# A four-layer gated cross-attention block on one Trainium2 core: another order for the setup, the last layer's steps and its tail

### Which function is being tuned?

```python
x = x + tanh(g_xattn[l]) * xattn_l(layernorm(x), ctx)      # l = 0, 1, 2, 3
x = x + tanh(g_ffn[l]) * ffn_l(layernorm(x))
# l = 0, 1: 16 heads of 64; l = 2: 4 heads of 32; l = 3: 16 heads of 8
# layer 3, attention
q, k, v = x @ w_q + b_q, context @ w_k + b_k, context @ w_v + b_v
scores = einsum('bqhd,bkhd->bhqk', q, k) * scale
out = einsum('bhqk,bkhd->bqhd', softmax(scores, -1), v).reshape(B, Lq, D) @ w_o + b_o
# layer 3, feed-forward
x_prev = concatenate([zeros((B, 1, C)), x[:, :-1, :]], axis=1)
xr, xk = mu_r * x + (1 - mu_r) * x_prev, mu_k * x + (1 - mu_k) * x_prev
ffn = sigmoid(xr @ W_r.T) * (square(relu(xk @ W_k.T)) @ W_v.T)
```

### What was edited?

In the setup the context products for keys and values are written to alternating PSUM banks, two blocks follow each other, and the remainder products of a pair go to the halves of one bank. The three groups of maxima of the first tile of the last layer are computed within the last blocks of the feed-forward of layer 2. In a step of the last layer the order is: projection of tile i-3, last feed-forward product of tile i-5, transpose of tile i+1, turned maxima of tile i-1, then scores, scores less maxima, scores, sums and values of tile i-2 one behind the other, scores, transpose of tile i-3, the two feed-forward products of tile i-4, queries of tile i+1, and the rest of the scores less maxima. The mix of a tile is thus one step ahead of its products. PSUM places are moved to fit, the last two tiles' values go to banks 0 and 1, and the tail has a new order and fewer warm products (11 warm products in the last layer where there were 22).

```diff
+    def kbank(n):
+        return bank[7 if n % 2 else 0]
+
+    def vbank(n):
+        return bank[0 if n % 2 else 1]
+
+    def rest_at(p):
+        return bank[5][:, 256 * (p % 2):256 * (p % 2) + B * C]
+
     def pe_pre16(pe):
 
         def kv(n):
             l, blk = divmod(n, HEAD2)
-            if n >= 1:
-                pe.wait_ge(S["kt_sb"], n)
-                pe.wait_ge(S["vt_sb"], n)
+            if n >= 2:
+                pe.wait_ge(S["kt_sb"], n - 1)
+                pe.wait_ge(S["vt_sb"], n if n % 2 == 0 else n - 1)
             if n in (0, 1, 4, 8, 12):
                 pe.wait_ge(in_96[(0, 1, 4, 8, 12).index(n)], 48 if n == 0 else 32)
             ctx = wc("ctx").rearrange("p (b k) -> p b k", b=B)[:, :, 0:KEYS]
-            pe.matmul(bank[0][:, 0:B * KEYS], wc(f"wk{l}", 128, 128 * blk), ctx, start=True, stop=True)
+            pe.matmul(kbank(n)[:, 0:B * KEYS], wc(f"wk{l}", 128, 128 * blk), ctx, start=True, stop=True).then_inc(S["k16_psum"], 1)
             if n == 14:
                 pe.wait_ge(S["xt_sb"], 1)
-            pe.matmul(bank[1][:, 0:B * KEYS], wc(f"wv{l}", 128, 128 * blk), ctx, start=True, stop=True).then_inc(S["kv_psum"], 1)
+            if n % 2:
+                pe.wait_ge(S["kt_sb"], n)
+            pe.matmul(vbank(n)[:, 0:B * KEYS], wc(f"wv{l}", 128, 128 * blk), ctx, start=True, stop=True).then_inc(S["kv_psum"], 1)
 
 
...
         def vo_rest(p):
             l = p // 4
-            if p >= 2:
-                pe.wait_ge(S["vor_sb"], p - 1)
+            if p >= 1:
+                pe.wait_ge(S["vor_sb"], p)
             for b in range(B):
                 for h in range(4):
                     n, r = 2 * p + h // 2, slice(64 * (h % 2), 64 * (h % 2) + 64)
-                    mm = pe.matmul(bank[5 + 2 * (p % 2)][32 * h:32 * h + 32, b * C:(b + 1) * C], VT[r, n % 4, b, P:KPAD],
+                    mm = pe.matmul(rest_at(p)[32 * h:32 * h + 32, b * C:(b + 1) * C], VT[r, n % 4, b, P:KPAD],
                                    w(f"wo{l}", 128, 128 * (n % HEAD2))[r, :], start=True, stop=True)
             mm.then_inc(S["vo_psum"], 1)
 
         for p in range(PAIRS):
+            g(2 * p)
             if p:
                 vo_main(p - 1)
-            g(2 * p)
-            kv(2 * p + 1)
+            else:
+                kv(1)
+            g(2 * p + 1)
             if p:
                 vo_rest(p - 1)
             if p == 6:
                 pe.wait_ge(in_c, 32)
                 pe.wait_ge(S["vt_sb"], 14)
                 pe_xT(pe, 0, 0)
-            g(2 * p + 1)
             if p + 1 < PAIRS:
                 kv(2 * p + 2)
+                kv(2 * p + 3)
...
         kt(0)
         for p in range(PAIRS):
             g(2 * p)
-            kt(2 * p + 1)
+            if p == 0:
+                kt(1)
+            g(2 * p + 1)
+            if p:
+                vor(p - 1)
             if p == 6:
                 act_xT(act, 0, 0)
-            g(2 * p + 1)
             if p + 1 < PAIRS:
                 kt(2 * p + 2)
-            if p:
-                vor(p - 1)
...
     def first3(eng, kind, b, k):
 
-        if b == 1 and k >= 1:
+        if b == 1 and 1 <= k <= 4:
             prepare(eng, kind, [3], k - 5)
+        if b == 1 and 4 <= k <= 7:
+            prepare(eng, kind, [3], k - 4)
...
             f2_side(pe, "pe", n)
-            if n == NF2 - 2:
-                pe.wait_ge(S["gelu_ready"], NF2 - 1)
-                pe_s3(pe, 0, 0)
+            if 0 <= n - NF2 + 4 < 3:
...
             f2_side(dve, "dve", n)
+            if 0 <= n - NF2 + 4 < 3:
+                dve_max3(dve, 0, n - NF2 + 4)
             if n == NF2 - 2:
-                dve_max3(dve, 0, 0)
+                dve_nhl(dve, 0)
+                dve_a_stats(dve, 3, 2)
...
     def s3_bank(t, g):
-        return (0, 4, 2)[g] if t == 0 else 0
+        return 2 if t == 0 else 0
 
     def pe_s3(pe, t, g):
         if g == 0:
             pe.wait_ge(S["q_sb"], TILES + t + 1)
         if t == 0 and g == 0:
             pe.wait_ge(S["g_sb"], KV0[4])
-        if t:
-            pe.wait_ge(S["max3"], 1 if (t, g) == (1, 0) else 3 * t + g)
-        if g == 0 and t >= 5:
-            pe.wait_ge(S["f3_u"], t - 4)
+        if (t, g) == (0, 0):
+            pe.wait_ge(S["ys_ready"], R2 + SELECTED)
...
-    y3_psum, mT_psum = bank[6][:, 0:P], bank[6][:, P:P + 64].bitcast(BF16)
-    rk3_psum, xT3_psum = bank[6][:, 0:2 * P], bank[6][:, 2 * P:3 * P]
-    fv3_psum, q3_psum, wo3_at = bank[0][:, 0:P], bank[6][:, 0:P], bank[7][:, 2 * P:3 * P]
+
+    mT_psum, xT3_psum = bank[6][:, 0:64].bitcast(BF16), bank[6][:, P:2 * P]
+    q3_psum, rk3_psum = bank[6][:, 0:P], bank[6][:, 2 * P:4 * P]
+    wo3_at = bank[7][:, 2 * P:3 * P]
+    LAST = TILES - 1
+
+    def y3_psum(t):
+        return bank[2][:, 0:P] if t == LAST else bank[6][:, 0:P] if t >= LAST - 2 else bank[2][:, P:2 * P]
+
+    def fv3_psum(t):
+        return bank[4][:, 0:P] if t == LAST else bank[1][:, 0:P] if t >= LAST - 3 else bank[7][:, 3 * P:4 * P]
 
...
     def pe_free1(pe, i):
         pe.wait_ge(S["q_sb"], TILES + min(i + 1, TILES))
+        if i >= 5:
+            pe.wait_ge(S["f3_relu"], i - 4)
 
     def pe_free2(pe, i):
-        if i == 0:
-            pe.wait_ge(S["q_sb"], TILES + 1)
-        if 1 <= i <= TILES:
-            pe.wait_ge(S["mt_sb"], i)
-        if i >= 4:
-            pe.wait_ge(S["y_sb"], 2 * TILES + i - 3)
-
-    def pe_free3(pe, i):
-        if i >= 4:
-            pe.wait_ge(S["f3_relu"], i - 3)
+        pe.wait_ge(S["mt_sb"], i)
+        if i + 1 < TILES:
+            pe.wait_ge(S["xt_sb"], 3 * TILES + i + 2)
...
     def pe_st(pe, t):
         pe.wait_ge(S["mt_sb"], t + 1)
         if t == 0:
-            pe.wait_ge(S["xupd"], BASE3)
+            pe.wait_ge(S["xupd"], BASE3 - 1)
         else:
             pe.wait_ge(S["ex3"], 3 * t)
+        if t >= 3:
+            pe.wait_ge(S["y_sb"], 2 * TILES + t - 2)
...
+    def pv3_at(t, part):
+        return bank[1 if t == LAST - 1 else 0][:, 0:C] if t >= LAST - 1 and part == 0 else bank[7][:, part * C:(part + 1) * C]
 
     def pe_pv3(pe, t, part):
         if part == 1:
             pe.wait_ge(S["ex3"], 3 * t + 3)
-            if t == 0:
-                pe.wait_ge(S["xupd"], BASE3)
-            else:
-                pe.wait_ge(S["o3"], t)
-        else:
             pe.wait_ge(S["xupd"], BASE3 + t)
-        o = bank[7][:, part * C:(part + 1) * C]
+            if t >= 3:
+                pe.wait_ge(S["f3_u"], min(t, LAST - 1) - 2)
+        elif t >= LAST - 1:
+            pe.wait_ge(S["max3"], 3 * TILES)
+        o = pv3_at(t, part)
         b = t // TPB
         for j in range(4):
             for r in range(4):
         mm.then_inc(S["pv3"], 1)
 
     def dve_rden(dve, t):
-        dve.wait_ge(S["pv3"], 2 * t + 1)
+        dve.wait_ge(S["pv3"], 2 * t + (1 if t >= LAST - 1 else 2))
         dve.reciprocal(rden[t % 2], bank[7][:, C:2 * C]).then_inc(S["rc3"], 1)
 
...
     def pe_wo3(pe, t):
         pe.wait_ge(S["o3"], t + 1)
-        if t < LAST:
-            pe.wait_ge(S["rc3"], t + 2)
         pe.matmul(bank[5][:, 0:P] if t == LAST else wo3_at, oT[t % 2], w("wo3"), start=True, stop=True).then_inc(S["wo3_psum"], 1)
 
     def dve_xupd3(dve, t):
         dve.wait_ge(S["wo3_psum"], t + 1)
+        if 2 <= t <= LAST - 2:
+            dve.wait_ge(S["f3_v"], t - 1)
         dve.wait_ge(S["xbias"], 3 * TILES + t + 1)
...
     def pe_y3(pe, t):
         pe.wait_ge(S["flnout"], 3 * TILES + t + 1)
-        pe.transpose(bank[2][:, 0:P] if t == LAST else y3_psum, xf[:, t % 2, :], ident).then_inc(S["y_psum"], 1)
+        if t < LAST - 2:
+            pe.wait_ge(S["ex3"], 3 * (t + 2) + 2)
+        pe.transpose(y3_psum(t), xf[:, t % 2, :], ident).then_inc(S["y_psum"], 1)
 
     def act_y3(act, t):
         b, i = divmod(t, TPB)
-        if t >= LAST - 1:
-            act.wait_ge(S["y_psum"], 2 * TILES + t + 1)
-        else:
-            act.wait_ge(*end1(t + 4))
-        act.activation(YT[:, b, 1 + i * P:1 + (i + 1) * P], bank[2][:, 0:P] if t == LAST else y3_psum, ACT.Copy).then_inc(S["y_sb"], 1)
+        act.wait_ge(S["y_psum"], 2 * TILES + t + 1)
+        if t < LAST - 2:
+            act.wait_ge(S["sr_psum"], t + 3)
+        elif t == LAST - 2:
+            act.wait_ge(*end2(TILES))
+        act.activation(YT[:, b, 1 + i * P:1 + (i + 1) * P], y3_psum(t), ACT.Copy).then_inc(S["y_sb"], 1)
...
     def pe_f3_v(pe, t):
         pe.wait_ge(S["f3_k2"], t + 1)
-        pe.wait_ge(S["max3"], 3 * min(t + 5, TILES))
         if t >= 1:
             pe.wait_ge(S["f3_u"], t)
-        pe.matmul(bank[4][:, 0:P] if t == LAST else fv3_psum, ge[:, t % 2, C:2 * C], w("wv"), start=True, stop=True).then_inc(S["f3_v"], 1)
+        pe.matmul(fv3_psum(t), ge[:, t % 2, C:2 * C], w("wv"), start=True, stop=True).then_inc(S["f3_v"], 1)
 
...
     def pe_attention3(pe):
         pe.wait_ge(S["gelu_ready"], NF2)
-        pe.wait_ge(S["xupd"], BASE3 - 1)
-        pe_s3(pe, 0, 1)
-        pe_s3(pe, 0, 2)
-        pe_s3(pe, 1, 0)
```

(223 more changed lines are left out.)

5 lines of the change are left out of this document (1 added, 4 removed).

### What did one profiled run look like?

One profiled execution on the slowest core, in us unless ns is written; L12 is line 12 of the kernel. 1 busy time (PEld: TensorE's weight loads), 2 busy tenths in 40 slices (PEclk: granted clock), 3 DMA queues, 4 the chain that ended last, 5 costly groups with the idle time before them and its releaser, 6 DMA issues.

```text
span 481.3 us, 11191 instructions
## 1 busy us (share of the span) xinstructions
PE 460.5 (96%) x4002; PEld 359.4 (75%) x4006; DVE 337.0 (70%) x930; ACT 261.9 (54%) x915; POOL 107.9 (22%) x231
## 2 busy tenths in 40 slices
PE   8999999999999999999999999997999999999976
PEld 4655688888888888887899887885876765667653
DVE  1465788888889888879776652677876466677633
ACT  3444778878777777776810223316865333534431
POOL 1000111111222422221020001044228111254342
PEclk9999999999999999999999999999999999999999
DMA  8910400000000000000454641330003410000000
GB/s 220 316 79 3 175 1 2 1 1 3 2 1 1 1 2 1 1 2 1 136 172 150 212 126 45 111 109 1 3 3 111 129 50 1 4 3 3 2 25 22
DMA packets 15030, 26.82 MB, mean 56 GB/s; under 512 B 2464, under 2 KB 5504, under 8 KB 14592
## 3 DMA queue, kind: packets, MB, share of 16 engines
q1 hardware_dynamic: 14576, 25.81, 17.3%
q10 hardware_dynamic: 400, 0.31, 0.2%
HBM read 25.45 MB, written 0.66 MB: 54 GB/s over the span
## 4 chain that ended last, share of the span: by engine, by line
PE 83%; DVE 7%; ACT 3%; issue 3%; POOL 3%; DMA 1%; POOLq 0%; SPq 0%; ACTq 0%; DVEq 0%
PE psum L597 14%; PE psum L667 12%; PE psum L1202 9%; PE psum L647 6%; PE psum L1639 3%; PE psum L1546 3%; PE psum L668 3%; PE psum L1533 3%; PE psum L286 2%; PE psum L1394 2%; PE psum L309 2%; PE psum L1732 2%; PE psum L1775 2%; PE psum L289 2%; PE psum L323 2%
## 5 line engine op out<-in xcount | busy, mean ns | idle before, releaser
L622 ACT ACTIVATE E<-psum,nm 128x154 f32<-128x154 f32 x288 | 110.1, 394 | 46.8 <-DVE nm L612 24.3
L597 PE MATMUL psum<-G,xT 128*128 128x308 f32 x256 | 82.5, 428 | 0.0
L667 PE MATMUL psum<-VOM,PT 128*128 128x128 f32 x576 | 76.4, 275 | 0.5 <-DVE X L686 0.4
L667 PEld LDWEIGHTS psum<-VOM,PT 128*128 128x128 f32 x576 | 70.0, 192 | 1.0 <-DVE X L686 1.0
L622 ACT ACTIVATION_READ_ACCUMULATOR E<-psum,nm 128x1 f32 x288 | 60.2, 209 | 0.0
L654 ACT ACTIVATE PT<-psum 128x640 f32<-128x640 f32 x72 | 50.6, 703 | 2.3 <-PE psum L648 2.2
L634 DVE TENSOR_TENSOR NM<-E,rr 128x512 f32<-128x512 f32 x72 | 50.0, 694 | 2.5
L597 PEld LDWEIGHTS psum<-G,xT 128*128 128x128 f32 x256 | 41.8, 191 | 10.5 <-issue 5.8
L647 PEld LDWEIGHTS psum<-cf_sb,NM 128*128 128x128 f32 x288 | 33.9, 141 | 18.8 <-issue 8.9
L647 PE MATMUL psum<-cf_sb,NM 128*128 128x128 f32 x288 | 43.8, 275 | 3.1 <-ACT PT L654 1.7
L1202 PE MATMUL psum<-w_sb 128*128 128x192 f32 x256 | 43.9, 326 | 0.0
(11 more groups left out here) (273 smaller groups left out, 888.1 us busy)
## 6 DMA issues: line engine op xcount, KB each, us to landing
VOM<-r_rows SPq DMA_DIRECT2D x32, 256.0 KB, 3.7
VOM<-r_rows SPq DMA_DIRECT2D x58, 128.0 KB, 3.0
w_sb<-in_w SPq DMA_DIRECT2D x1, 2056.0 KB, 7.2
w_sb<-in_w SPq DMA_DIRECT2D x1, 1610.0 KB, 12.8
w_sb<-in_w SPq DMA_DIRECT2D x1, 1024.0 KB, 9.8
w_sb<-in_w SPq DMA_DIRECT2D x5, 192.0 KB, 7.2
w_sb<-in_w SPq DMA_DIRECT2D x3, 256.0 KB, 6.6
X<-in_x SPq DMA_DIRECT2D x1, 512.0 KB, 12.2
```

The lines of the kernel that those rows point to most:

```text
L597: mm = pe.matmul(dst, lhs, G[l % 2][:, t // TPB, h:h + 2, :], start=True, stop=(l != 1))
L622: a = act.activation(E[:, u % 2, j, 0:KEYS], sview(u)[j // 2][:, (j % 2) * KEYS:(j % 2 + 1) * KEYS], ACT.Exp, bias=nm[:, u % 2, j:j + 1], ...
L667: pe.matmul(o, PT[:, u % 2, j, :], VOM[l % 2][:, t // TPB, 4 * g + j, :], start=(g == 0 and j == 0), stop=False)
```

### How fast was the old version?

| what | value |
|---|---|
| time, median of three runs | 483.01 us (482.4 to 483.14) |
| profiled execution: its time, its span | 483.1 us, 481.3 us |
| busy in the span: PE, DVE, ACT, POOL | 96%, 70%, 54%, 22% |
| shares of the chain that ended last: PE, DVE, ACT, POOL | 83%, 7%, 3%, 3% |
| granted TensorE clock in all 40 slices | 90% or more |
| mean of one context product record in the setup, keys (L286), values (L289) | 490 ns, 440 ns |
| chain in one step, scores with keys on partitions (L1732), pieces of eight records each: first, next | 0.43 us, 0.28 us |
| last exponentials of the last tile (L1755): start, length | 464.94 us, 0.30 us |

### What was expected?

TensorE was taken to set the pace in every stage that changes. Gains of 3 + 1.5 + 1.5 + 2 + 1 = 9 us, less 2 us for new waits, gave 476 us, range 471.5 to 480.5 us.

### Did it help?

Faster: a run takes 1.2% less time than it did.

The changed kernel takes 477.01 us (median of four runs, 476.93 to 477.54) where the kernel before takes 482.94 us beside it: a ratio of 0.9881 with a 95% interval of 0.9864 to 0.9898, 5.9 us less. The profiled execution took 477.04 us, its span is 475.3 us, 6.0 us less than before.

The account below looks back on a forecast made before the run.

Parts of the forecast that it names:

- new waits: Last layer's steps: VectorE takes update, statistics, output, then two maxima of 1.12 us, each gating the next scores; 2 us lost.
- the mix in the steps: Last layer's steps: TensorE's rk product waits behind GpSimd's mix, 3.7 us in seven places; 3 us of it gone.
- the entry: Start of last layer: TensorE waits 1.2 us for split maxima; maxima move into feed-forward, two warm products go; 1.5 us gained.
- the end: Tail: last value product begins only at 469.09, behind the update of X; its own bank gives back about 2 us.
- the setup: Setup: context products for keys average 490 ns against 440 for their partners, 1.6 us over 32; 1 us taken.
- The grouping by shape: Last layer: two changes of shape fewer, 0.15 us each, 0.3 us a step, 1.5 us over five full steps.
- The strongest way to the other side: Last layer: VectorE's maxima come late by over 1 us a step, seven steps, giving back everything and more: 485 us; slower 0.07.

### Why the forecast of 7 us was nearly right although half of its terms were not

**The outcome.** Forecast were 476 us, as 9 us of gains less 2 us of new waits. The kernel gained 5.9 us (482.94 to 477.01) because its end (the last step of the last layer and the tail) got shorter by 4.5 us and its setup by 1.5 to 2 us, less 1.3 us lost in between. The greatest single cause is the output projection of tile 6, which no longer stands between the last sums and values: with it put back the kernel lost 3.1 of the 5.9 us. The steps before the last one, for which the order was made, lost 0.8 us. That the sum came out so near is in part luck: the forecast had 3.6 us too much for the mix in the steps and for the entry, and 3 to 3.5 us too little for the end and the setup.

**The end, forecast 2 us, measured 4.5 us.** It was forecast that the last value product no longer stands behind the update of X for the tile before it. That was right and undersized. From the rest of the scores of tile 7 to its projection TensorE took 6.95 us before and 4.10 us after. With the projection of tile 6 put back between the sums and the values of tile 7, with the waits that it had there (and VectorE's and GpSimd's order to match), the kernel lost 3.1 us by the ratios (0.9945 against 0.9881), 2.4 us in the span: this order is the greatest single cause. The forecast put the gain down to the values' own bank, which frees them from the update of X; in that run this wait was 0.54 us (0.44 us in the kernel before). The larger one, 1.17 us, was the projection's wait for the reciprocal that VectorE takes of the sums just made, and 0.66 us more went to the normalised rows of tile 6, late for the same reason. In the kernel before, the reciprocal lay under a wait of 0.85 us for a mix in the same place, so this part and the next overlap. What the change does is to issue the projection of tile 6 in the last step, ahead of those sums, so that it waits for nothing and the update lies under other work. The other 2 us of the 4.5 were read from the two traces and not run alone. TensorE's waits for the mix on GpSimd in the last step and the tail, 0.85, 0.85 and 1.04 us before, are not there after. The first two go because the feed-forward is a step earlier. The third, the mix of tile 6, goes because the change also moves this mix to VectorE, where it takes 0.9 us (467.71 to 468.64) instead of 1.8 us on GpSimd (471.85 to 473.66). Nine warm products fewer in the tail (about 0.2 us each, most of the old ones stood just ahead of a wait) are a rival for a part of it that no run tried.

**The mix in the steps, forecast 3 us, measured 0.9 us.** TensorE's waits for the mix before were 3.7 us in seven places, and the forecast spread them evenly, 0.5 us a step. The timeline has 0.22 us in each of four steps, and 0.85, 0.85 and 1.04 us in the last step and the tail. That the longest was 1.0 us stood beside the total. The wait did vanish, but most of it was the end's, and is counted there.

**The grouping by shape, forecast 0.3 us a step, measured about 0.25.** The order has two changes of shape fewer in a step (eight instead of ten). TensorE's work in a full step, the step less its waits, is 9.34 - 0.22 = 9.12 us before and 9.32 - 0.46 = 8.86 us after. With the two feed-forward products moved between sums and values, two more changes of shape cost 0.31 us in the timeline. In the setup two changes fewer in each period of two blocks made it 5.23 us instead of 5.38, 0.15 us net of about 0.2 us that a copy on ScalarE takes back. So a change of shape costs about 0.15 us on TensorE here (0.13 in the step, 0.155 with the products moved, 0.18 in the setup by that estimate), beside what engines wait for each other. The Trainium skill ("TensorEngine Tiling (Array Packing)", Key Properties) says that changing the tiling mode drains TensorE; the rows agree in that the first product behind another shape takes longer (0.79 us, 0.68 behind its own).

**The new waits, forecast 2 us, measured 2.25 us and enough to sink the steps.** It was forecast that VectorE, which now takes update, statistics and output and then the maxima, would be late. In the steps up to tile 6 TensorE waited 1.39 us before and 3.64 us after: 0.85, 0.46 and 0.48 us for maxima, 0.64, 0.52 and 0.69 us for split maxima. Against 1.45 us less work that is the loss of 0.8 us. With the first maxima moved ahead of output and statistics on VectorE, and TensorE's order untouched, the three waits for maxima vanished, a full step took 8.80 us instead of 9.32, and the kernel 475.4 us, a ratio of 0.9842 against 0.9881. So the steps did not fail on their order on TensorE, but in good part on the order of a second engine; its busy share (71%) doesn't show that. The strongest way to the other side, over 1 us a step and 485 us, did not come: in three steps TensorE waited for maxima, 0.85 us at most.

**The entry, forecast 1.5 us, measured nothing.** It was forecast that the first tile's maxima, moved into the feed-forward, save TensorE's wait of 1.2 us, and two warm products. With them moved back, and all else as changed, the kernel took the same time (477.45 us, 0.9887 against 0.9881), although in step 4 it lost 0.46 us to a collision of VectorE and GpSimd that has nothing to do with the entry. The 1.2 us were one wait with two causes behind each other: when the split maxima came early, TensorE waited 0.39 us for them and 0.60 us for the normalised rows of tile 2, whose statistics had gone through GpSimd.

**The setup, forecast 1 us, measured 1.5 to 2 us.** Alone on the kernel before it took 480.8 us against 482.9 us. The forecast took all of it from the mean of one product and missed 0.56 us of idle time at the second product with the query weights, which ended because ScalarE's copy of the keys is now released by the key product and not by the value product behind it.

**What stays open.** 0.95 us of the 6.0 us between the two spans lie ahead of the first product with the query weights. With the same instructions there, that product started between 5.6 and 6.6 us in six profiles, and at 7.0 us in the only profile of the kernel before. About 0.2 us of it can be the earlier copy of the keys. The medians do not need this stretch to explain them (5.9 us, with an interval of about 0.8 us either way, against 5.05 us between the spans counted from this product on), but one profile of before can't show whether it is typical. The 0.5 us that the stretch from the setup to tile 0 loses is partly spread: it took 351.8 to 352.0 us in the three profiles with the first maxima in their old place and 352.0 to 352.3 in the four with them in the feed-forward.

### What carries over to other kernels?

Read a total of waits by its places before it is spread over a loop: one timeline of the waits gives which of them recur and which belong to the drain. When a loop is put in a new order for one engine, follow every result to the engine that makes it, and put the operation that releases the next product first there; moving one operation ahead on VectorE was worth 1.9 us here, more than the grouping by shape on TensorE (1.45 us). Look also at the end of the pipeline for a product that needs another engine's result and stands between two groups that are ready: in the last tile, where little else can fill the wait, one such projection cost 2.4 us.

### What did the runs show of the hardware?

A change of shape between products costs TensorE about 0.15 us each time, as worked out above from three places.

VectorE and GpSimd held each other up when two of their instructions started together, and which of the two lost was not the same in every run. In the run with the first maxima moved ahead on VectorE, the subtraction that splits the maxima ran beside the mix. VectorE's timeline, then GpSimd's, of that run:

```profile
418.94 0.43 DVE L1680 CAST NR<-nm 128x64 bf16<-128x64 f32 x1
419.42 0.69 DVE L1682 TENSOR_TENSOR NR<-nm,NR 128x64 bf16<-128x64 f32 x1
```

```profile
419.41 0.61 POOL L1867 TENSOR_TENSOR w_sb<-w_sb 128x256 f32<-128x256 f32 x1
```

The same two instructions with the full change:

```profile
419.01 0.70 POOL L1867 TENSOR_TENSOR w_sb<-w_sb 128x256 f32<-128x256 f32 x1
419.02 0.23 DVE L1682 TENSOR_TENSOR NR<-nm,NR 128x64 bf16<-128x64 f32 x1
```

Where nothing runs beside them, cast and subtraction take 0.20 and 0.23 us. In the first pair the subtraction started 0.01 us behind GpSimd's product and ended 0.09 us behind its end (420.11 against 420.02), and TensorE waited for it: that is 0.46 us of the 1.16 us in step 4. In the second pair the starts are as close, but VectorE takes its usual 0.23 us and GpSimd's product 0.70 instead of 0.61 us. Of the five profiles of the new order, VectorE lost in two (also in the one with the first tile's maxima back) and GpSimd in three, with starts 0.01 us or less apart in all: a difference of 0.46 us in one wait between two such runs is no effect of the edit as such. The Trainium skill ("SBUF — State Buffer", Who interferes with whom) says that a VectorE instruction with two inputs in SBUF contends with a GpSimd instruction that reads SBUF, that the ports they share are locked for one of the two at a time, and that the order of issue decides which one blocks. The traces agree in that one of the two is held up and the other is not.
